# Splitting the last weight piece and moving the flag's maximum behind two narrow additions

**Trace summary.** One profiled execution on the slowest core, in us unless ns is written; L12 is line 12 of the kernel. 1 busy time (PEld: TensorE's weight loads), 2 busy tenths in 40 slices (PEclk: granted clock), 3 DMA queues, 4 the chain that ended last, 5 costly groups with the idle time before them and its releaser, 6 DMA issues.

```text
span 55.2 us, 1105 instructions; the slowest of 8 cores (53.4 to 55.2 us)
## 1 busy us (share of the span) xinstructions
PE 47.0 (85%) x391; PEld 36.6 (66%) x392; DVE 38.3 (69%) x103; ACT 32.4 (59%) x66; POOL 13.2 (24%) x33
## 2 busy tenths in 40 slices
PE   2999995989999987997919999999999686679920
PEld 2999974866756856883709999888887253237610
DVE  0700889596089199469841988999999999149970
ACT  0900827032399668025924799999999999600520
POOL 4300008998000000400049999200000000000000
DMA  0479999989999999999999999999999999992264
GB/s 0 82 220 288 277 269 322 344 145 89 85 85 90 88 88 74 83 86 93 88 85 83 93 77 74 98 72 87 86 89 80 88 85 81 85 76 15 60 228 107
DMA packets 3752, 6.41 MB, mean 116 GB/s; under 512 B 673, under 2 KB 2209, under 8 KB 3618
## 3 DMA queue, kind: packets, MB, share of 16 engines
q0 software_dynamic: 2592, 3.15, 72.2%
q1 hardware_dynamic: 1008, 3.12, 19.2%
q10 hardware_dynamic: 146, 0.07, 0.6%
HBM read 15.24 MB, written 0.52 MB: 285 GB/s over the span
## 4 chain that ended last, share of the span: by engine, by line
PE 34%; DMA 32%; DVE 18%; POOL 6%; issue 3%; ACT 3%; DVEq 0%
DMA f_w_linear<-wl 32%; PE f_bank L266 11%; PE f_bank L323 7%; PE f_bank L271 4%; PE f_bank L308 4%; PE f_bank L315 3%; POOL f_w_linear L247 3%; PE f_bank L286 3%; DVE f_x L558 2%; DVE f_x_less L555 2%; DVE f_bn L563 2%; DVE f_seen L503 2%; DVE f_xq L572 2%; POOL f_rms L258 2%; DVE f_e L632 2%
## 5 line engine op out<-in xcount | busy, mean ns | idle before, releaser
L351 PE MATMUL f_bank<-f_x_T,f_w_gating 128*128 128x256 fp8e4 (+1 forms) x160 | 14.4, 251 | 0.0
L351 PEld LDWEIGHTS f_bank<-f_x_T,f_w_gating 128*128 128x128 fp8e4 x160 | 13.0, 98 | 1.3
L381 PE MATMUL f_bank<-f_w_linear,f_acts 128*128 128x384 fp8e4 (+1 forms) x64 | 8.2, 274 | 1.9 <-DMA f_w_linear<-wl 1.8
L381 PEld LDWEIGHTS f_bank<-f_w_linear,f_acts 128*128 128x128 fp8e4 x64 | 4.6, 98 | 5.5 <-DMA f_w_linear<-wl 4.0
L323 PE MATMUL f_bank<-s_W,f_h_T 128*128 128x256 f32 x32 | 7.7, 390 | 0.0
L266 PE MATMUL f_bank<-f_idle 128*128 128x128 bf16 x66 | 6.3, 285 | 1.0 <-DVE f_idle L512 1.0
L266 PEld LDWEIGHTS f_bank<-f_idle 128*128 128x128 bf16 x66 | 6.0, 135 | 1.0 <-DVE f_idle L512 1.0
L323 PEld LDWEIGHTS f_bank<-s_W,f_h_T 128*128 128x128 f32 x32 | 5.6, 190 | 1.5 <-DVE f_h_T L548 0.5
L247 POOL DMA_DIRECT2D f_w_gating<-wg x8 | 4.6, 607 | 6.5 <-DMA s_x_t<-x 6.5
L503 DVE SCALAR_TENSOR_TENSOR f_seen<-f_w_gating,f_seen 128x512 uint32<-128x512 uint32 x8 | 5.5, 684 | 0.0
L247 POOL DMA_DIRECT2D f_w_linear<-wl x10 | 5.4, 545 | 0.0
(11 more groups left out here) (93 smaller groups left out, 58.9 us busy)
## 6 DMA issues: line engine op xcount, KB each, us to landing
f_w_gating<-wg POOLq DMA_DIRECT2D x8, 256.0 KB, 17.6
s_x_t<-x SPq DMA_DIRECT2D x2, 512.0 KB, 5.9
s_W<-W SPq DMA_DIRECT2D x1, 1024.0 KB, 11.2
f_w_linear<-wl POOLq DMA_DIRECT2D x3, 192.0 KB, 15.6
s_first<-first SPq DMA_DIRECT2D x1, 546.0 KB, 8.5
out<-f_e SPq DMA_DIRECT2D x2, 192.0 KB, 2.0
f_w_linear<-wl POOLq DMA_DIRECT2D x2, 96.0 KB, 17.4
f_w_linear<-wl POOLq DMA_DIRECT2D x3, 64.0 KB, 17.9
```

Source lines behind the costliest of these rows:

```text
L351: mm = pe.matmul(dst[j % 2][:, i * OWN + r0:i * OWN + r1], w[:, g, k, i * P:(i + 1) * P], x_T[:, k, r0:r1], start=(k == 0), stop=(k == KD ...
L381: mm = pe.matmul(y_ps[c * OT + t], acts8[:, k, t * P:(t + 1) * P], w8_linear[c][:, k, :], start=(k == 0), stop=(k == HB - 1))
```

**Starting point.**

- time, median of 3 runs: 56.7 us
- the profiled execution's own time: 56.61 us
- its span on the slowest core (core 4): 55.2 us
- spans of the 8 cores: 53.4 to 55.2 us
- busy: TensorE, VectorE, ScalarE, GpSimd: 85%, 69%, 59%, 24%
- transfers casting weights (software queue): 72.2% of 16 DMA engines' span
- last group in the chain that ended last: DMA f_w_linear<-wl 32%

**Computes.**

```python
def _L0_ffn_ref(x, w_gating, w_linear):          # FEATURES 512, HIDDEN 2048
    def _qdot(x, w, out_dtype=BF16):
        return jnp.dot(x.astype(E4M3), w.astype(E4M3), preferred_element_type=out_dtype)
    ff_gate = _qdot(x, w_gating[0])
    gate_value = jax.nn.gelu(ff_gate)
    ff1 = _qdot(x, w_gating[1])
    activations = gate_value * ff1
    outputs = _qdot(activations, w_linear)
    return outputs
x = x + _L0_xattn_ref(ctx_512, _layernorm(x, axis=-1), ...)
x = x + _L0_ffn_ref(_layernorm(x, axis=-1), L0_ffn_w_gating, L0_ffn_w_linear)
```

**Change tried.** The last piece of `w_linear`, of two blocks of 128 rows by 128 columns, becomes two pieces of one block, each with a transfer, a semaphore and a step of TensorE's loop of its own. `LATE` goes from 2 to 3, so ScalarE squares the two-block piece ahead of them and then each single block; VectorE looks at the same pieces as before, and the small matmul adds one more late sum. In VectorE's program the maximum over `seen` and the step that makes `bad` move behind the two narrow additions.

```diff
 WL_PARTS = [(0, 4, 0), (4, 4, 0), (8, 4, 0), (12, 2, 0), (14, 2, 0),
-            (0, 4, 1), (4, 4, 1), (8, 4, 1), (12, 2, 1), (14, 2, 1)]
+            (0, 4, 1), (4, 4, 1), (8, 4, 1), (12, 2, 1), (14, 1, 1), (15, 1, 1)]
...
-        LATE = 2
+        LATE = 3
...
             see("l7")
+            add_rows(2)
+            add_rows(3)
             step(V.tensor_reduce(big[:, :], seen[:, 0:256], AX.X, ALU.max))
             V.scalar_tensor_tensor(out=bad[:, :], in0=big[:, :], scalar=BIG_SCALE, in1=known_bad[:, :],
                                    op0=ALU.mult, op1=ALU.add).then_inc(bad_ready, 1)
-            add_rows(2)
-            add_rows(3)
             dve.wait_ge(bad_summed, 1)
```

**Predicted.** The prediction took the last store, which ScalarE issues behind its squares, to bound the end, with the flag just hidden: 56.7 - 0.3 for the store + 0.1 for the transfer = 56.5 us, range 56.1 to 56.9.

**Outcome.** Run time went up by 1.5%.

The changed kernel took 57.03 us (median of 6 runs, 56.9 to 58.02) against 56.72 us for the kernel before (median of 6 runs, 56.47 to 57.12); the ratio is 1.0147 with a 95% interval of 1.009 to 1.0203. It is slower, and the forecast was 56.5 us.

A forecast was written before the change was run, and what follows sets the result against it.

The forecast's parts named there:

- the maximum and its step leave the path of the output: On VectorE, before the narrow additions: moving both behind the additions takes 0.54 us off the path of the output.
- The last store: Issued from ScalarE's queue at the end: forecast at 53.2 instead of 53.5 us, held by ScalarE's third square, gain 0.3.
- The squares: On ScalarE, late weight pieces: 128 columns should take 0.31 us, period about 0.50; the last of three starts at 52.76.
- the additional transfer costs at most 0.1 us: Loading the split last weight piece: one more transfer, no more bytes, allowed 0.05 to 0.1 us.
- the flag moves by about 0.45 us: At the kernel's end: the flag comes later by about 0.45 us with the maximum behind the additions.
- 0.45 of flag and 0.3 of store leave some 0.15, so the flag stays just hidden: On SyncE at the end: of its 0.9 us wait for the last store after the flag, some 0.15 remains.
- The way to a slower kernel that the prediction named: Late weight landings: additional transfer costs at most 0.28 us, the flag, now last, the rest: 57.0 us; slower by over 1%: 0.10.

**Why the prediction was wrong.**

The main cause of the slowdown is that the flag comes later and had no room to. In the traces of the two kernels, with the weights landing level (51.65 and 51.71 us), the flag ended at 53.60 before and at 54.13 after, and the time ended 3.01 and 2.90 us behind it, at 56.61 and 57.03. With the kernel before and only the flag held back by 0.80 us, by two additional maxima on VectorE behind the last addition, all additions and stores in place, the time rose by 0.79 us, to 57.31 us against 56.52 (ratio 1.0105, 1.005 to 1.0161).

Point by point:

- That the maximum and its step leave the path of the output was right. The narrow additions started 0.83 us behind the first late square instead of 1.34.
- The last store was forecast at 53.2 instead of 53.5 us because ScalarE's third square would hold it. It was issued at 53.06 with weights that landed 0.06 us later, a gain of 0.50 us on that core. The squares were sized right (0.31 us for 128 columns, starts 0.60 and 0.49 apart), but they were not what the store waited for: the last, begun at 52.80, was done at 53.11, and the store was issued at 53.06, 0.03 us after VectorE's additions ended. This miss was in the kernel's favour and bought nothing.
- That the additional transfer costs at most 0.1 us fits: with the split and the third square alone the kernel took 56.62 us against 56.72. The ratio, 1.0007 (0.9955 to 1.0059), leaves room for up to 0.3 us; in that run's trace the late squares began at 51.66 us, as before.
- That the flag moves by about 0.45 us was right: 0.47, from 1.80 to 2.27 us behind the landing.
- The step that failed is "0.45 of flag and 0.3 of store leave some 0.15, so the flag stays just hidden". The room was read from one queue: SyncE had waited 0.9 us for the last store after it had the flag. SyncE did gain what was forecast: it was through at 54.9 us instead of 55.2. But all five engines wait for the flag, load it and branch, not SyncE alone. TensorE's branch takes 0.38 to 0.49 us, where SyncE's takes 0.06; after the change it is the last instruction of the span, at 55.2. Measured to the end of the whole execution, the room was 0.1 us at most: before, the flag ended 3.01 us ahead of the time, and in the kernels in which it comes well behind the store, 2.90 to 3.06. From landing to time the changed kernel took 0.36 us more (5.32 against 4.96), of the 0.47 by which the flag moved.
- The reading also went by the span, which could not show it: both kernels have 55.2 us. TensorE's branch accounts for a span that did not get shorter. The rise in time lies behind the last record: 1.41 us beyond the span before, 1.83 after. That the later flag brings it is shown by holding it: with the two additional maxima 2.0 us lie beyond the span. Which engine carries it there is not shown.
- The way to a slower kernel that the prediction named gave 57.0 us, and 57.03 was measured. That the numbers meet is luck: it charged 0.28 us for the additional transfer, and with the split alone the kernel was not slower. Its second half, a flag that is now last, is what happened.

That the store had no room either is shown by holding it: with one more square of 0.42 us ahead of its issue the kernel before took 57.01 us against 56.52 (ratio 1.0086, 1.0043 to 1.0129). This also put ScalarE's read of the flag back by 0.4 us, so the landing of the store is the likelier cause, not the only possible one. The two ends were level within 0.1 us, and a change that advances one by 0.5 us and puts the other back by as much loses.

The Trainium skill, "Runtime: NRT & Kernel Launch", section "The ~15µs preamble/postamble breakdown", states that a barrier in which all engines are waited for follows the kernel, and gives about 1.5 us for it. The traces agree only in part: a fixed step behind the last engine would leave the same time beyond the span everywhere, and it was 1.41 us before and 1.83 after; the records end with the span, so these can't be divided. The Trainium skill, "Runtime: NRT & Kernel Launch", section "Instruction fetch mechanics", says that a taken branch to code outside the fetched window stalls on the fetch. The 0.38 to 0.49 us of TensorE's branch against 0.06 to 0.08 on the others would fit, but no run here took it apart.

What stays open: the ratio of 1.0147 would be 0.8 us, more than the 0.36 us of the tail and the 0.31 us between the medians (57.03 and 56.72). The low end of its interval, 1.009, is 0.5 us. That the change makes the kernel slower does not hang on it: five of its six executions took 56.90 to 57.16 us and the sixth more, and of the six of the kernel before five took 56.47 to 56.78 and one 57.12. Moving the maximum behind the additions without the split gave 1.0044 (0.9987 to 1.0101), and the changed kernel without the maximum 1.0009 (0.9941 to 1.0076), where a gain over before had been expected. The landing of the last pieces on the slowest core lay between 51.55 and 52.20 us in the eight traces, which these few runs do not average out. What the engines do in the 1.4 to 2.0 us behind the span is not recorded.

**What to carry to other kernels.**

A kernel that ends on a flag read by every engine has two ends, the last store and the flag, and they are weighed to the end of the execution, not to the end of the span or by the wait of one queue. Before work is moved from one path behind the other, hold each back alone by a known amount: if both make the kernel slower by nearly that amount, as here by 0.49 us for 0.44 of store and by 0.79 for 0.80 of flag, they are level, and only work that leaves both paths brings time. When a small sum on TensorE runs beside VectorE's additions, putting its input behind them makes maximum, sum and comparison a chain of their own.

**What was not expected of the hardware.**

- The same conditional branch takes 0.064 us on SyncE, 0.065 to 0.084 on GpSimd, ScalarE and VectorE, and 0.38 to 0.49 on TensorE, on every core of the eight traces. The Trainium skill, "Advanced Engine Details and Errata", section "Control Flow Timing", gives about 108 ns for a compare and branch. These traces lie on both sides of it, and the measurement decides.
- What lies between the slowest core's span and the time of the execution is no constant: it was 1.33 to 1.50 us in all executions of the kernel before, of the split alone and of the store held, and 1.80 to 2.0 us in all but one (1.33) of the kernels in which the flag's comparison comes 0.3 us or more behind the last store's issue. It does not hang on which engine ends the span: in the changed kernel without the maximum SyncE ended it, 0.07 us behind TensorE's branch, and 1.87 us lay beyond. Two kernels of equal span can so differ by 0.4 us.
- ScalarE's queue issued a store at 53.06 us while its last square, begun at 52.80, was still being read out from 53.02 on for 0.19 us. In the kernel without the maximum the issue came at 53.42, in the read-out from 53.36 on. In these traces the issue did not wait for ScalarE's own arithmetic on other data.
